# GpSimd splits the weights of the later experts after the gates instead of ahead of them

## The edit

Before expert 1, in ffn0a and ffn1a only, GpSimd waits until all four groups are normalised. Before expert 2, in all four FFNs, it waits for the gates of that FFN. In ffn0b and ffn1b experts 0 and 1 are split without a new wait.

```diff
                 for e in range(E):
                     if L == "ffn0a" and e % 2 == 0:
                         pool.wait_ge(s_w0[e // 2], 4 * DMA)
+                    if e == 1 and L in ("ffn0a", "ffn1a"):
+                        pool.wait_ge(q["xn"], NQ)
+                    if e == 2:
+                        pool.wait_ge(s_gate, NF[L] + 1)
                     for w in range(2):
```

## What the kernel has to compute

```python
x = x + 0.5 * ffn0(layernorm(x))     # ffn0a
x = x + attn0(layernorm(x))
x = x + 0.5 * ffn0(layernorm(x))     # ffn0b
x = x + 0.5 * ffn1(layernorm(x))     # ffn1a
x = x + attn1(layernorm(x))
x = x + 0.5 * ffn1(layernorm(x))     # ffn1b

# ffn0, 2048 rows of 128, 8 experts, hidden width 512
probs = softmax(x @ router_w.T + router_b + 0.1 * expert_weights(x))
top_p, top_i = top_k(probs, 2); top_p = top_p / top_p.sum()
h = gelu(x @ w1[e] + b1[e]); expert_out[e] = h @ w2[e] + b2[e]
out = sum of top_p * expert_out[top_i]
# ffn1: the same routing without the language term, silu(gate) * up, width 256
```

## Baseline

| | us |
|---|---|
| time, median of 3 runs | 2002.53 (2002.39 to 2003.96) |
| the profiled execution, its own time | 1990.53 |
| its span | 1988.7 |
| GpSimd busy in all | 114.7 |

### One profiled run, no edit

How to read it: one execution, slowest core, us unless ns; L and a number is a source line. 1 busy time by engine, 2 the same in 40 slices (tenths; PEclk the granted TensorE clock), 3 DMA queues, 4 the chain that set the end, 5 groups by cost and what they waited for, 6 DMA issues and landing times.

```text
span 1988.7 us, 35715 instructions
## 1 busy us (share of the span) xinstructions
PE 1812.9 (91%) x12048; PEld 1046.0 (53%) x12048; DVE 1477.4 (74%) x2654; ACT 1337.9 (67%) x1780; POOL 114.7 (6%) x143
## 2 busy tenths in 40 slices
PE   3899979999996899979996999999999999996998
PEld 2677743333333677757773544444444444434776
DVE  6988863200004888888888899999999999927887
ACT  1777736888985577745542487877788787883554
POOL 6000000000005100040000000000000000005000
PEclk9999987999998799979997599999999999997999
DMA  5000000000000200000000000000000000000000
GB/s 140 1 1 0 0 11 1 1 1 1 1 1 1 64 1 0 0 0 1 0 0 0 1 2 2 2 3 2 2 2 2 2 2 2 2 2 1 6 5 11
DMA packets 20471, 13.90 MB, mean 7 GB/s; under 512 B 6464, under 2 KB 17440, under 8 KB 20352
## 3 DMA queue, kind: packets, MB, share of 16 engines
q1 hardware_dynamic: 20352, 12.22, 2.2%
HBM read 10.90 MB, written 1.31 MB: 6 GB/s over the span
## 4 chain that ended last, share of the span: by engine, by line
PE 56%; DVE 24%; issue 14%; ACT 4%; DVEq 1%; SPq 0%; DMA 0%; ACTq 0%
PE PS L332 16%; DVE PM L1052 15%; PE PS L350 13%; PE PS L498 7%; PE PS L485 6%; DVE XN L835 3%; PE PS L583 2%; PE PS L507 2%; PE PS L399 1%; PE PS L489 1%; PE PS L339 1%; ACT SCR L785 1%; ACT SCR L776 1%; PE PS L421 1%; PE PS L310 1%
## 5 line engine op out<-in xcount | busy, mean ns | idle before, releaser
L1052 DVE TENSOR_REDUCE PM<-PS 128x1 f32<-128x512 f32 x1024 | 620.0, 681 | 15.7 <-PE PS L583 10.6
L785 ACT ACTIVATE SCR<-PS 128x1024 f32<-128x1024 f32 x512 | 522.8, 1024 | 139.6 <-PE PS L485 139.2
L332 PE MATMUL PS<-XS,WS 128*128 (+1 forms) x1536 | 398.9, 407 | 12.9 <-ACT XN L725 10.3
L485 PE MATMUL PS<-STK,STK 32*128 32x512 f32 (+1 forms) x1664 | 393.5, 485 | 6.5 <-ACT SCR L776 3.5
L583 PE MATMUL PS<-STK,STK 32*128 32x512 f32 x1024 | 382.8, 515 | 9.1 <-DVE PM L1052 3.9
L711 ACT CAST HS<-XN 128x512 fp32r<-128x512 f32 x384 | 235.9, 618 | 181.3 <-DVE XN L910 181.3
L332 PEld LDWEIGHTS PS<-XS,WS 128*128 128x128 f32 x1536 | 297.8, 196 | 90.0 <-issue 17.6
L507 PE MATMUL PS<-SCR,VA 128*32 128x256 f32 (+1 forms) x4096 | 327.0, 391 | 12.5 <-DVE OS L1004 9.7
L485 PEld LDWEIGHTS PS<-STK,STK 32*128 32x128 f32 x1664 | 154.3, 183 | 323.4 <-issue 193.7
L776 ACT ACTIVATE SCR<-PS 128x1024 f32<-128x1024 f32 (+3 forms) x320 | 261.6, 936 | 46.9 <-PE PS L489 39.0
L350 PE MATMUL PS<-HS,WS 128*128 128x512 f32 x1152 | 283.0, 390 | 7.4 <-DVE HS L914 7.4
(11 more groups left out here) (132 smaller groups left out, 1024.5 us busy)
## 6 DMA issues: line engine op xcount, KB each, us to landing
W<-in_L_ffn_w SPq DMA_DIRECT2D x16, 256.0 KB, 5.6
W<-in_L_ffn_W SPq DMA_DIRECT2D x8, 256.0 KB, 3.9
W<-in_L_ffn_W SPq DMA_DIRECT2D x8, 128.0 KB, 4.0
out<-X SPq DMA_DIRECT2D x4, 256.0 KB, 2.3
WA<-in_wa SPq DMA_DIRECT2D x2, 256.0 KB, 3.4
XN<-in_headspread SPq DMA_DIRECT2D x1, 512.0 KB, 3.4
STK<-max_rows SPq DMA_DIRECT2D x32, 8.0 KB
CON<-in_sel SPq DMA_DIRECT2D x1, 384.0 KB, 5.8
```

The source lines that it names most:

```text
L332: ins = pe.matmul(PS[:, 4 + c, :], wa[x][:, e, c * P:(c + 1) * P], XS[:, y, bass.ds(g * QT, QT)], start=(i == 0), stop=(i == 2))
L485: ins = pe.matmul(PS[:, bank + i, 0:width], STK[1][rows(j), hg, kb * P:(kb + 1) * P], STK[0][rows(j), hg, q0:q0 + width], start=True, stop ...
L785: nc.scalar.activation(prob[:, k % 2, 2 * part:2 * part + 2, :], PS[:, 2 * part:2 * part + 2, :], ACT.Exp, scale=SCALE1).then_inc(q["ex"], 1)
L1052: v.tensor_reduce(PM[:, (k % HG) * BPT + quarter, i:i + 1], PS[:, 5 + turn[1] % 3, :], AX_X, ALU.max).then_inc(q["mused"], 1)
```

## On the chip

Faster: a run takes 1.2% less time than it did.

The changed kernel takes 1979.65 us (median of 4 runs, 1970.38 to 1985.02) against 2002.46 us for the kernel before (4 runs, 2001.27 to 2003.96). That is 22.8 us less, a ratio of 0.9881 with a 95% interval of 0.9843 to 0.9919 (some 16 to 31 us). The profiled execution took 1985.02 us, with a span of 1983.2 us.

A forecast was written before the change was run, and what follows sets the result against it. Each FFN's start was taken as bound by a serial VectorE, TensorE and ScalarE chain, held up by GpSimd, with TensorE the next limit. Gain 35.8 minus 18.6 us given back nets 17: 1985.5 us, range 1976 to 1994.

The forecast's parts named there:

- The cause: FFN starts: GpSimd's weight splitting holds up VectorE's sixteen normalising operations, 10.79 to 15.19 us against 4.19 with GpSimd idle.
- TensorE as the next limit: FFN starts: turning and logits on TensorE limit the gain; logits 7.8, 10.2, 7.0 and 6.7 us earlier.
- The gates: Gates of ffn0a: 12.7 us against 8.5 us in ffn0b, so 4.1 us more gain.
- What the loop gives back: Start of the expert loop: splits moved there cost 5.5 us per ffn0, 3.8 per ffn1, 18.6 in all.
- The part ahead of the loop: Three second parts of XS, ahead of the expert loop: about 1.5 us lost per FFN.
- The rest, in the loop: Expert loop: 0.3 us lost per subtraction beside splits, for the three or four experts still unsplit.
- No wait for a split: Expert loop: TensorE should not wait; expert 2 ready about 4 us after the gates, wanted 10 us after them.
- The feared other side: Expert loop: splitting falls behind TensorE's 5.7 us per expert, some 11 us lost per FFN, about 2010 us; slower: 0.03.
- The sum: Whole kernel: 35.8 us gained minus 18.6 us given back, net 17 us.
- the loop's term: Expert loop, with the XS parts ahead of it: 18.6 us given back in all.

## Looking back

### Why the prediction was right, and where it was off

**The cause.** The kernel became 22.8 us faster because GpSimd's weight splitting no longer runs beside the serial start of each FFN, where VectorE's steps from SBUF to SBUF had to wait for it. The sixteen normalising operations went from 15.2, 15.2, 12.2 and 10.8 us to 4.19 us in all four FFNs. With the same kind of splits put back beside the normalisation, and all else as changed, they took 15.2, 13.8, 10.8 and 8.8 us and the kernel took 2013.4 us, more than the 2002.5 us of before. The Trainium skill, SBUF — State Buffer, section "Who interferes with whom", says that VectorE shares a read and a write port with GpSimd, and that a VectorE instruction with two SBUF inputs contends with a GpSimd instruction that reads SBUF but not with one that only writes it. The runs agree: beside GpSimd memsets the two-operand steps stayed at 0.17 us, while beside a GpSimd subtraction one of them took 1.12 us. The normalising steps have one streamed operand and wait beside either kind: beside splits the sixteen took up to 15.2 us, beside memsets 15.0.

**TensorE as the next limit.** It was forecast that the time freed per normalisation, put at 8 to 11 us, would not arrive whole, as turning and logits on TensorE follow on each other. What was freed was 11.0, 11.0, 8.0 and 6.6 us, so the lower end was misread for ffn1b, but the sum didn't use it. The logits came 7.5, 11.2, 6.7 and 6.4 us earlier where 7.8, 10.2, 7.0 and 6.7 had been worked out. This was right: they ended 11.9 to 12.0 us after the normalisation began, against 11.7 forecast, and in ffn0a 7.8 us after the last row was normalised. The 1.0 us more in ffn0b comes from the steps ahead of the normalisation, which gave back 3.5 us there where at most 2.4 had been put.

**The gates.** 4.1 us were expected from ffn0a's gates, and they went from 12.7 to 8.5 us. All gains together: 35.8 us forecast, 35.9 measured in the trace; the close match is in part luck, as 1.0 us too little in ffn0b made up for a little too much in the others. The forecast doesn't say how much hangs on the wait for the gates in all four FFNs. With only a wait for the normalisation the kernel took 1996.5 us, since the splits then ran through the gates, which took 17.9, 16.6, 10.8 and 10.8 us in place of 8.5, 8.5, 6.2 and 6.2. That cost had been put too low before the run, at 12 to 13 us for the ffn0 gates: it was scaled from a case in which the splits ended partway through the gates.

**What the loop gives back.** This is the step that was mis-sized: 18.6 us forecast, 14.8 us in the traces. The part ahead of the loop, the three subtractions that make second parts of XS, was put at 1.5 us per FFN, 6.0 in all. They went from 1.90 to between 3.55 and 4.08 us, and the start of the loop's VectorE work came 0.9, 2.2, 1.8 and 1.8 us later after the gates, 6.7 in all, so this part was slightly too small. The rest, in the loop, was put at 0.3 us for each subtraction beside splits, 4 us per ffn0 and 2.3 us per ffn1, 12.6 in all. What was left for the loop itself was 2.7, 1.5, 2.7 and 1.2 us, 8.1 in all. The subtractions were not the cheaper part: 31 of them were stretched, by 0.47 us on average, and VectorE spent 14.6 us more on them. What failed is that the forecast took VectorE's whole loss for a loss of the loop, while 8.1 of 14.6 us reached it. A likely reason, which no run isolates, is that TensorE has the longer work per expert in ffn0, 5.74 us against VectorE's 5.33 us, so that part of a wait is hidden behind it. With nothing split beside the loop (TensorE used one expert's parts for the six that were left out) the kernel took 1968.7 us, and the time from the gates' end to the stage's end was within 0.8 us of before in each FFN; this shows that the splits are the whole of it.

**No wait for a split.** It was forecast that TensorE would not wait for a split, as expert 2 would be ready about 4 us after the gates and wanted 10 us after them. Right: it was split 4.0 us after the gates of ffn0a and wanted 16 us after them, and none of TensorE's waits in the trace names GpSimd. The feared other side, where splitting falls behind TensorE's 5.7 us per expert, didn't come. GpSimd took 29.5 us for six experts in ffn0a in place of some 23, which is 4.9 us each.

**The sum.** 35.9 minus 14.8 is 21.1 us in the traces; the median moved by 22.8, and 17 had been forecast. Of the 5.8 us between forecast and median 3.8 are the loop's term. The rest is smaller than the spread of the changed kernel's own runs (1970.4 to 1985.0).

### What to carry to other kernels

A helper engine with no data on the critical chain can still stretch it: put GpSimd's elementwise work where VectorE waits or works from PSUM, not beside a chain of small SBUF-to-SBUF steps that read two operands or are TENSOR_SCALARs. Beside splits the price was about one GpSimd operation for each such VectorE step, whatever the step's own length (sixteen normalising steps in 15.2 us, beside pairs of 0.61 and 1.26 us), so count steps and not their busy time. It isn't a fixed rule: beside memsets of 1.8 us two steps went by for each. Moving the work costs something where it lands (here 14.8 of 35.9 us); look for a stretch in which VectorE has slack, and check both directions, as the helper slows down too.

### What the runs showed of the hardware that was not expected

- Small operations lose most. In the gates beside splits a 0.29 us step with two operands took 0.58 to 1.31 us, and the whole chain in ffn0a doubled, from 8.5 to 17.9 us.
- Not every step from SBUF to SBUF waits: reciprocals stayed at 0.25 us and reductions at 0.22 to 0.29 us beside splits, and a reciprocal stayed at 0.25 us beside memsets.
- The wait goes both ways. Beside the loop GpSimd's cast took 1.08 us instead of 0.61, and its subtraction up to 1.81 us instead of 1.26.
- Attention 0, the same code in all kernels, took 362.8 us in one profiled execution and 373.8 to 376.4 us in others. By the windows view of before (us, busy time of each engine, then PEclk) and of after, one 40 us stretch shows it:

Windows view, before:
```profile
330.00:370.00 40.00, 39.55 (x294) 15.69 (x290) 13.93 (x23) 29.02 (x36) 0.00 (x0) 0.94 0.00 1
```
Windows view, after:
```profile
322.00:362.00 40.00, 40.00 (x200) 13.36 (x193) 9.00 (x15) 20.98 (x25) 0.00 (x0) 0.56 0.00 1
```
TensorE was granted 0.94 of full speed in the first and 0.56, close to the lower level of 1.2 GHz, in the second, and did 294 matmuls against 200. In both it had been busy in the stretch before (36.6 and 37.2 of 40 us, at 0.67 and 0.63). What decides between the two isn't shown here; a single pair of profiles would have put the gain at 5.5 us instead of 22.8.
